# A transformer layer with routed experts: tokens chosen in token layout, gates taken straight from the tanh, norms on VectorE

**Profiler page.** The page is one execution under the profiler, slowest core; times in us unless marked ns, Lnnn a source line. Parts: engine busy times, 40 slices in busy tenths (PEclk is TensorE's granted clock), DMA queues, the critical chain, the costliest instruction groups (busy, mean ns, idle before and its releaser), DMA issues.

```text
span 114.6 us, 2476 instructions
## 1 busy us (share of the span) xinstructions
PE 105.1 (92%) x839; PEld 82.5 (72%) x839; DVE 80.6 (70%) x222; ACT 72.2 (63%) x177; POOL 59.1 (52%) x122
## 2 busy tenths in 40 slices
PE   5999999999899999999899985899999999999930
PEld 2663443855686576978688875799899999988930
DVE  0079859698998967975777676879433499878730
ACT  4022559899999968796963246996479655228500
POOL 7028991045571990369798988888610000006900
PEclk9999999999999999999999999999999999999996
DMA  3899999791000000000000000000000000000012
GB/s 93 315 410 423 423 435 367 283 410 74 0 3 9 3 0 0 0 6 0 0 0 0 6 0 0 0 0 6 0 0 0 6 6 0 0 0 6 6 47 59
DMA packets 3281, 9.72 MB, mean 85 GB/s; under 512 B 576, under 2 KB 1728, under 8 KB 2496
## 3 DMA queue, kind: packets, MB, share of 16 engines
q1 hardware_dynamic: 2976, 9.25, 20.5%
q10 hardware_dynamic: 288, 0.26, 0.8%
HBM read 9.25 MB, written 0.26 MB: 83 GB/s over the span
## 4 chain that ended last, share of the span: by engine, by line
PE 35%; DVE 18%; POOL 17%; ACT 14%; issue 6%; DMA 4%; SPq 1%; POOLq 0%; DVEq 0%; ACTq 0%
ACT probs L603 6%; PE turn_ps L1047 4%; DMA x_sb<-in_x 4%; PE score_ps L932 4%; PE turn_ps L943 4%; PE head_ps L954 4%; PE score_ps L1029 4%; PE misc_ps L975 3%; DVE won L1466 3%; DVE work L1469 3%; PE score_ps L1069 3%; PE misc_ps L866 3%; DVE wsum L1251 2%; POOL rstd L430 2%; POOL causal_b L403 2%
## 5 line engine op out<-in xcount | busy, mean ns | idle before, releaser
L491 POOL TENSOR_TENSOR probs<-probs,rinv 128x512 f32<-128x512 f32 x16 | 16.3, 1039 | 11.8 <-DVE rinv L1357 11.8
L603 ACT ACTIVATE probs<-score_ps,negmax 128x128 f32<-128x128 f32 x64 | 17.8, 408 | 1.9 <-PE turn_ps L943 1.1
L1029 PE MATMUL score_ps<-xfT,w_sb 128*128 128x128 f32 x128 | 16.6, 277 | 0.1
L1029 PEld LDWEIGHTS score_ps<-xfT,w_sb 128*128 128x128 f32 x128 | 15.3, 192 | 0.4 <-ACT probs L673 0.3
L497 POOL TENSOR_SCALAR ctx_sb<-ident,gate 128x128 f32<-128x128 f32 x8 | 4.7, 607 | 20.5 <-DVE gate L1546 20.5
L673 ACT ACTIVATE probs<-score_ps 128x512 f32<-128x512 f32 x16 | 9.2, 593 | 8.3 <-PE score_ps L1029 8.3
L1344 DVE TENSOR_REDUCE negmax<-score_ps 128x4 f32<-128x512 f32 x16 | 10.3, 680 | 1.3 <-PE score_ps L932 1.3
L1355 DVE TENSOR_REDUCE rsum<-probs 128x4 f32<-128x512 f32 x16 | 10.7, 666 | 0.0
L943 PE MATMUL turn_ps<-ident,probs 128*128 128x128 f32 x64 | 9.2, 278 | 0.4 <-ACT probsT L611 0.3
L943 PEld LDWEIGHTS turn_ps<-ident,probs 128*128 128x128 f32 x64 | 7.0, 141 | 2.8 <-issue 1.8
L954 PE MATMUL head_ps<-probsT,v_sb 128*64 128x128 f32 x128 | 8.8, 279 | 0.0
(11 more groups left out here) (191 smaller groups left out, 226.9 us busy)
## 6 DMA issues: line engine op xcount, KB each, us to landing
ctx_sb<-in_ctx SPq DMA_DIRECT2D x4, 1024.0 KB, 10.9
w_sb<-in_w SPq DMA_DIRECT2D x2, 1024.0 KB, 18.1
wq_sb<-in_w_q SPq DMA_DIRECT2D x1, 512.0 KB, 5.7
wv_sb<-in_w_v SPq DMA_DIRECT2D x1, 512.0 KB, 10.5
wo_sb<-in_w_o SPq DMA_DIRECT2D x1, 512.0 KB, 14.7
ctxk_sb<-in_ctx_k ACTq DMA_DIRECT2D x2, 128.0 KB, 2.9
wk_sb<-in_w_k SPq DMA_DIRECT2D x2, 128.0 KB, 3.0
x_sb<-in_x SPq DMA_DIRECT2D x1, 256.0 KB, 4.7
```

The costliest lines, as they stand in the source:

```text
L491: nc.gpsimd.tensor_tensor(probs[:, i % PB], probs[:, i % PB], rinv[:, i, :].unsqueeze(2).to_broadcast([P, 4, T]), ALU.mult).then_inc(scale ...
L603: a = nc.scalar.activation(probs[:, i % PB, j, :], score_ps[i % 4][:, j * T:(j + 1) * T], ACT.Exp, bias=negmax[:, i, j:j + 1])
L1029: mm = nc.tensor.matmul(score_ps[k % 2][:, (2 * e2 + f) * T:(2 * e2 + f + 1) * T], w1_sb[:, 2 * ep + e2, f * P:(f + 1) * P], xfT[:, b, :], ...
```

**Old kernel.**

| what | value |
|---|---|
| time, median of 3 runs | 116.16 us (116.09 to 116.9) |
| profiled execution: its time / its span | 116.39 us / 114.6 us |
| TensorE busy | 105.1 us (92%) |
| VectorE busy | 80.6 us (70%) |
| ScalarE busy | 72.2 us (63%) |
| GpSimd busy | 59.1 us (52%) |
| chain that ended last | PE 35%, DVE 18%, POOL 17%, ACT 14%, issue 6%, DMA 4% |
| granted TensorE clock, mean | 0.99 |

**Computes.**

```python
x = x + attention(layernorm(x), ctx) @ w_o              # causal, so only the first 128 keys count

V = layernorm(x)                                         # second block
K = exp(V @ Wk1.T + bk1);  Q = sigmoid(V @ Wq1.T + bq1)
O_ar = cumsum(K * V) / (cumsum(K) + 1e-6) * Q
K2 = sigmoid(0.02 / sqrt(D) * (shift(V) @ Wk2.T + bk2))  # shift: one token later
S2 = cumsum(K2 * (V - shift(O_ar)))
O_ma = S2 * shift(Q * 0.02 / sqrt(D))
x = x + (O_ar + O_ma) @ Wproj.T + bproj

xt = layernorm(x)                                        # third block, 512 tokens
probs = softmax(xt @ Wg)                                 # 512 x 8
sel = each expert's 64 tokens of highest probability (ties: the lowest index)
expert_of = best of the experts that chose the token, or of all if none did (ties: the lowest)
x = x + probs[expert_of] * (gelu(xt @ W1[expert_of]) @ W2[expert_of])
```

**Change tried.**

- The gates are not made from the tanh by a pass of their own: products take `tanh + 1` with a factor of one half elsewhere. Four passes per sequence leave GpSimd, two come to VectorE.
- The norms of the second and third block are applied by VectorE with mean and 1/std, no longer by ScalarE with a shift that GpSimd computes.
- Chosen tokens are marked in token layout: the lowest winning probability of each expert is broadcast to all partitions by TensorE, and the rank among equal probabilities is a sum of small products with triangular and full matrices of ones.
- The diagonals of sequence 1 are made by GpSimd (0 to 4) and ScalarE (5 to 7).
- The result is stored in two transfers, one issued by SyncE (sequences 0, 1), one by ScalarE (2, 3).
- The order of the steps of all engines is another, the 16 copies of turned probabilities are split 4 and 12 between VectorE and ScalarE (before 7 and 9), and PSUM banks are assigned anew.

```diff
-        TURN_DVE = (1, 3, 4, 6, 9, 13, 14)
-        TURN_ACT = (0, 2, 5, 7, 8, 10, 11, 12, 15)
+        TURN_DVE = (0, 4, 8, 11)
+        TURN_ACT = (1, 3, 2, 5, 6, 7, 9, 10, 12, 13, 14, 15)
...
 # GpSimd
-            def norm_factors(b, m, var, r, sh, mv_done, var_done, rstd_done, shift_done):
-                pool.wait_ge(mv_done, since(mv_done) + b + 1)
-                nc.gpsimd.tensor_scalar(var[:, b:b + 1], m[:, b, 1:2], EPS_LN, None, ALU.add).then_inc(var_done, 1)
+            def norm_factors(b, m, r, var_done, rstd_done):
                 pool.wait_ge(var_done, since(var_done) + b + 1)
-                nc.gpsimd.tensor_tensor(r[:, b:b + 1], var[:, b:b + 1], minus_half[:, 0:1], ALU.pow).then_inc(rstd_done, 1)
-                pool.wait_ge(rstd_done, since(rstd_done) + b + 1)
-                nc.gpsimd.tensor_scalar(sh[:, b:b + 1], m[:, b, 0:1], r[:, b:b + 1], -1.0, ALU.mult, ALU.mult).then_inc(shift_done, 1)
+                nc.gpsimd.tensor_tensor(r[:, b:b + 1], m[:, b, 1:2], minus_half[:, 0:1], ALU.pow).then_inc(rstd_done, 1)
...
-            def gate_levels(b):
-                nc.gpsimd.tensor_scalar(Q_sb[:, b], tq_sb[:, b], 0.5, 0.5, ALU.mult, ALU.add).then_inc(Q_done, 1)
-                nc.gpsimd.tensor_scalar(K2_sb[:, b], tk_sb[:, b], 0.5, 0.5, ALU.mult, ALU.add).then_inc(K2_done, 1)
-                nc.gpsimd.tensor_tensor(QK2_sb[:, b], Q_sb[:, b], K2_sb[:, b], ALU.mult).then_inc(QK2_done, 1)
-            def sums_by_gates(b):
-                nc.gpsimd.tensor_tensor(SQK2_sb[:, b], KVc_sb[:, b], QK2_sb[:, b], ALU.mult).then_inc(SQK2_done, 1)
-            def shifted_products(b):
-                nc.gpsimd.tensor_tensor(K2V_sb[:, b, 0:T - 1], K2_sb[:, b, 0:T - 1], xaT[:, b, 1:T], ALU.mult).then_inc(K2V_done, 1)
-                nc.gpsimd.tensor_tensor(SQ_sb[:, b], KVc_sb[:, b], Q_sb[:, b], ALU.mult).then_inc(SQ_done, 1)
-                nc.gpsimd.tensor_scalar(Q2_sb[:, b], Q_sb[:, b], LEAK / D ** 0.5, None, ALU.mult).then_inc(Q2_done, 1)
-            def post_oar(b):
-                nc.gpsimd.tensor_tensor(Oar_sb[:, b], SQ_sb[:, b], Kc_sb[:, b], ALU.mult).then_inc(Oar_done, 1)
+            def twice_second_gate(b):
+                nc.gpsimd.tensor_scalar(K2_sb[:, b], tk_sb[:, b], 1.0, None, ALU.add).then_inc(K2_done, 1)
+                nc.gpsimd.tensor_tensor(K2V_sb[:, b, 0:T - 1], K2_sb[:, b, 0:T - 1], xaT[:, b, 1:T], ALU.mult).then_inc(K2V_done, 1)
+            def leaking_gate(b):
+                c = LEAK / D ** 0.5 / 4
+                nc.gpsimd.tensor_scalar(Q2_sb[:, b], tq_sb[:, b], c, c, ALU.mult, ALU.add).then_inc(Q2_done, 1)
...
 # ScalarE
-            def norm2(b):
-                nc.scalar.activation(xa_sb[:, b], x1_sb[:, b], ACT.Identity, bias=shift2[:, b:b + 1],
-                                     scale=rstd2[:, b:b + 1]).then_inc(ln2_out[b], 1)
...
+            def write_out():
+                for b in OUT_SCALAR:
+                    act.wait_ge(y_step[b], since(y_step[b]) + NE - PE_EXPERTS[b] + (1 if PE_EXPERTS[b] else 0))
+                a, z = OUT_SCALAR[0], OUT_SCALAR[-1] + 1
+                act.dma_start(out[a:z].rearrange("b t d -> t b d"), y_sb[:, a:z]).then_inc(stored, 16)
...
 # TensorE
-            def post_picks():
-                for n in range(2):
-                    t = nc.tensor.transpose(pick_ps[:, n * ROWS:(n + 1) * ROWS], sel[:, n * T:(n + 1) * T],
-                                            ident[0:ROWS, 0:ROWS])
-                t.then_inc(selT_ps, 1)
+            def spread_least():
+                pe.wait_ge(least_done, since(least_done) + 1)
+                nc.tensor.transpose(least_bank[:, 0:NE], least[:, 0:1].to_broadcast([NE, P]), ident[0:NE, 0:NE]).then_inc(least_ps, 1)
+            def rank_ties():
+                pe.wait_ge(ties_done, since(ties_done) + 1)
+                nc.tensor.matmul(rank_bank[:, 0:B * NE], least[:, 1:2].to_broadcast([NE, P]),
+                                 less[:].rearrange("p b e -> p (b e)"), start=True, stop=False, skip_group_check=True)
+                pe.wait_ge(eq_done, since(eq_done) + 1)
+                nc.tensor.matmul(rank_bank[:, 0:B * NE], until[:], tie[:].rearrange("p b e -> p (b e)"),
+                                 start=False, stop=False, skip_group_check=True)
+                for b in range(1, B):
+                    m = nc.tensor.matmul(rank_bank[:, b * NE:B * NE], ones_b[:], tie[:, 0:B - b].rearrange("p b e -> p (b e)"),
+                                         start=False, stop=(b == B - 1), skip_group_check=True)
+                m.then_inc(rank_ps, 1)
...
+                hidden(15)
+                spread_least()
                 answer(10)
+                rank_ties()
                 answer(11)
                 answer(12)
                 answer(13)
-                post_picks()
-                hidden(15)
                 answer(14)
                 answer(15)
+                combine(2, 0)
+                combine(2, 1)
+                combine(1, 0)
...
 # VectorE
+            def add_eps(b, m, mv_done, var_done):
+                nc.vector.tensor_scalar(m[:, b, 1:2], m[:, b, 1:2], EPS_LN, None, ALU.add).then_inc(var_done, 1)
+            def post_weighted(b):
+                nc.vector.scalar_tensor_tensor(SQ_sb[:, b], tq_sb[:, b], 1.0, KVc_sb[:, b], ALU.add, ALU.mult).then_inc(SQ_done, 1)
+            def post_oar(b):
+                nc.vector.scalar_tensor_tensor(Oar_sb[:, b], SQ_sb[:, b], 0.5, Kc_sb[:, b], ALU.mult, ALU.mult).then_inc(Oar_done, 1)
...
-                done(nc.vector.tensor_scalar(sel_eq[:], probE[:], least[:, 0:1], 0.0, ALU.is_equal, ALU.add, accum_out=ties[:]))
-                done(nc.vector.tensor_tensor(least[HALF:HALF + NE, 1:2], least[0:NE, 1:2], ties[0:NE], ALU.subtract))
-                done(nc.vector.tensor_tensor_scan(tie_rank[:], ones_e[:], sel_eq[:], 0.0, ALU.mult, ALU.add))
-                done(nc.vector.scalar_tensor_tensor(tie_rank[:], tie_rank[:], least[:, 1:2], sel_eq[:], ALU.is_le, ALU.mult))
-                nc.vector.scalar_tensor_tensor(sel[:], probE[:], least[:, 0:1], tie_rank[:], ALU.is_gt, ALU.add).then_inc(sel_done, 1)
+            def mark():
+                dve.wait_ge(least_ps, since(least_ps) + 1)
+                nc.vector.tensor_tensor(by_half(tie[:]), prob_in_order, per_expert(least_bank[:, 0:NE]), ALU.is_equal).then_inc(eq_done, 1)
+                nc.vector.tensor_tensor(by_half(above[:]), prob_in_order, per_expert(least_bank[:, 0:NE]), ALU.is_gt).then_inc(route_step, 1)
```

More of the change, by code:

```diff
@@ L193, in perceiver_layer @@
         veq = sb("veq", [P, B, NE])
[L194 to L197, removed]
+        onward = sb("onward", [P, B, NE])
+        first = sb("first", [P, B, NE])
+        best = sb("best", [P, B, NE])
         gate = sb("gate", [P, B, NE])
@@ L221, in perceiver_layer @@
[L221 to L230, removed]
+            ln1_var ln1_rstd ln1_out ln1_T xnT_ready proj proj_act proj_dve scores maxes probs_done sums
@@ new lines, in perceiver_layer @@
+            ctx_squared w_squared ksum_done wsum_done bound_ps bound_step flag_ready g_room g_ctx g_staged
+            g_qk_ps g_qk g_scores_ps g_masked g_max g_values g_exp g_turned g_turned_sb g_pv g_rec g_head""".split()
+        s = {n: sem(n) for n in names}
+        (ld_x, ld_wv, ld_wq, ld_wo, ld_attn, ld_ffn1, ld_ffn2, stored, consts_ident, consts_done, zero_done,
+         ln1_stats, ln1_mv, ln1_var, ln1_rstd, ln1_out, ln1_T, xnT_ready, proj, proj_act, proj_dve, scores,
+         maxes, probs_done, sums, rsums, scaled, probs_T, pt_act, pt_dve, headsT_ps, headsT_done, attn_ps,
+         x1_done, ln2_stats, ln2_mv, ln2_var, ln2_rstd, x1b_done, ln2_T, kq_ps, K_done, tq_done, tk_done,
+         Q2_done, K2_done, K2V_done, hb_done, KV_done, Kc_done, KVc_done, Krec_done, SQ_done, Oar_done,
+         Oma0_done, S2_done, proj_ps, x2_done, ln3_stats, ln3_mv, ln3_var, ln3_rstd, ln3_T, logits_ps,
+         lmax_done, lexp_done, lrec_done, probE_ps, top_step, least_done, ties_done, least_ps, eq_done,
+         rank_ps, route_step, gates_done, h1_ps, gelu_done, h2_ps, ctx_squared, w_squared, ksum_done,
+         wsum_done, bound_ps, bound_step, flag_ready, g_room, g_ctx, g_staged, g_qk_ps, g_qk, g_scores_ps,
+         g_masked, g_max, g_values, g_exp, g_turned, g_turned_sb, g_pv, g_rec, g_head) = [s[n] for n in names]
@@ L235, in perceiver_layer @@
         diag_done = [sem(f"diag_done{i}") for i in range(3)]
+        diag_act = sem("diag_act")
+        K2O_done = [sem(f"K2O_done{b}") for b in range(B)]
+        Oma_done = [sem(f"Oma_done{b}") for b in range(B)]
         combined = [sem(f"combined{i}") for i in range(3)]
@@ L300, in perceiver_layer @@
         rows_ps = (misc_ps, misc_ps, misc_ps, head_ps)
[L301 to L307, removed]
+        turn2_ps = (misc_ps, misc_ps, head_ps, misc_ps)
+        gate_ps = (misc_ps, misc_ps, head_ps, head_ps)
+        mix_ps = (misc_ps, misc_ps, head_ps, misc_ps)
+        turn3_ps = (misc_ps, misc_ps, misc_ps, head_ps)
```

(138 more changed lines are left out.)

445 lines of the change are left out of this document (196 added, 249 removed).

**Estimate beforehand.** The prediction took TensorE to bound the kernel. Its terms, -1.0 us idle time, -0.7 us combining, +0.5 us ranking and -0.3 us transfer, summed to -1.5 us, giving 114.6 us, between 112.6 and 116.8 us.

**After the run.** Change in run time: -1.5%.

The kernel after takes 114.34 us (113.99 to 114.58), the kernel before on the same chip 116.12 us (116.06 to 116.9): a ratio of 0.9846, 95% interval 0.9809 to 0.9884, so 1.78 us or 1.5% faster. The profiled execution of after took 114.22 us; its span is 112.2 us, before 114.6 us.

What follows compares the result with a forecast made beforehand.

Steps and rivals of the forecast that it cites:

- half of the idle time between 62 and 80 us back: Middle stage, 62 to 80 us: moving passes from GpSimd to VectorE returns about half of TensorE's 2.03 us idle, -1.0 us.
- The gates 1.5 us sooner: Selection: gates, ready at about 104 us, come some 1.5 us sooner; alone no gain, as TensorE's experts end at 104.70 us.
- Combining without waits: Combining stretch, 104.70 to 109.80 us: 20 products need 4.4 us when nothing waits, -0.7 us.
- The ranking costs TensorE 0.5 us: Selection: ranking the marked tokens on TensorE adds an estimated 0.5 us to that engine.
- The halved transfer: End of kernel: halving the last transfer, behind the last sum ending at 110.32 us, gives perhaps -0.3 us.
- The way to end slower: Attention: orders and ScalarE copies delay TensorE; middle stage: VectorE becomes the chain; about 118 us; slower by over 1%: 0.18.

**Why the prediction was right or wrong.**

The forecast of 114.6 us, faster, met the measured 114.34 us. That the number fits is in part luck: the sum of -1.5 us was nearly right, but its largest term had the wrong cause and the wrong place, and a gain of about the same size, for which the sum had no term, stood in its stead.

**The main cause.** The gain comes mainly from the new orders of the steps in attention. With these orders alone in the kernel before (with the split of copies that belongs to them, and the norm and the input of sequence 0 on VectorE, where those orders have them), the old gates, selection, diagonals and transfer left as they were, the kernel took 114.43 us, 0.9895 of before (0.9858 to 0.9931), where the whole change gives 0.9846 (0.9809 to 0.9884). With these orders and the split alone undone in the kernel after, it took 115.82 us, 1.0002 of before. Order and split were not parted. In the traces the place is the stretch from the second to the third output projection: TensorE needs 9.91 instead of 10.89 us for the same products. Its weight loads stand still there for 1.28 instead of 2.15 us. Named waits explain little of this: one of 0.61 us for the norm of sequence 1, ahead of which its turn no longer stands, became one of 0.48 us ahead of weighted values. Gaps of 0.17 to 0.19 us between groups of products, seven before and four after, explain more; the profile shows no wait for them, and why the new order has fewer was not taken apart. What was saved reached the end: from the third projection to the first expert block TensorE took 10.28 us before and 10.25 us with the orders alone. The two tests do not add up: undoing the orders takes the whole gain, while the orders alone give 1.2 of 1.8 us by the ratios, whose intervals overlap. What the rest of the change adds, at most some 0.6 us, was seen only together with the new orders.

**The step that failed: half of the idle time between 62 and 80 us back, -1.0 us, because GpSimd is relieved.** GpSimd's load there did fall, 16.09 to 8.93 us, and TensorE's idle time did not, 2.03 and 2.08 us. From the third output projection to the first expert block 0.14 us was gained. TensorE's waits in that stretch, 1.53 us before, were 1.37 us after; the longest, 0.90 us for a sequence normalized by ScalarE, became one of 0.73 us for one normalized by VectorE. GpSimd's place in the chain of waits was read as its price; but with the old gates on GpSimd and only the new attention orders the first expert block came as soon behind the second output projection (20.16 us) as in the kernel after (20.05 us). The relief is not idle either: with the gates put back on GpSimd in the new order of the middle stage the kernel took 116.46 us, and 115.71 us with the sums on VectorE, since norm factors and sums then wait behind them. It is a condition of that order, not a gain over before.

**The gates 1.5 us sooner move nothing by themselves: right within the noise.** With the old selection put back the kernel took 114.27 us, 0.9873 of its before against 0.9846. The gates came 2.97 us earlier, but only 0.91 us of this is the shorter selection (1.19 us against the kernel with the old selection put back), the rest an earlier start.

**Combining without waits, -0.7 us: right for the stretch.** In the chain it fell from 5.09 us (104.70 to 109.79) to 4.48 us, -0.61 us; counted to the end of the last sum, from 5.76 to 4.95 us. In the kernel before GpSimd made eight diagonals one after the other, 104.08 to 108.77 us, and TensorE met them; after, the gates come 2.2 us ahead of the first product and GpSimd makes five. Most of it comes with the earlier gates: with the diagonals shared and the old selection the stretch was still 5.57 us. In the total time this gain was not shown by itself: with the orders of attention undone combining was as short, 4.96 us, and the kernel no faster than before.

**The ranking costs TensorE 0.5 us: too high a little.** Broadcast and ranking take 0.15 and 0.52 us in the chain, and the two transposes that they replace took 0.31 us, so +0.36 us net. **The halved transfer, -0.3 us: right in the span**, 4.28 to 4.04 us from the end of the last sum to the end of the span. But time less span of the profiled executions rose from 1.79 us (116.39 less 114.6) to 2.02 us (114.22 less 112.2), so that no gain in the time is shown.

**The way to end slower: the orders and 12 copies on ScalarE would make TensorE wait in attention.** The opposite came about. ScalarE's load between 36 and 56 us fell from 16.71 to 15.63 us, and the orders were the gain. The forecast had counted the new orders as a risk and given them no term in the sum, as TensorE's 19.60 busy of 20 us looked full. That share hid the gaps: in the stretch of the gain the same products showed 10.46 us busy before and 9.60 us after.

**What to carry to other kernels.**

A stage in which an engine looks 96% busy (10.46 of 10.89 us) can still give back a microsecond when its fixed order is changed: compare how long the same set of instructions takes between two common points, not its busy share. For TensorE the idle time of the weight loads showed the gaps (2.15 us) that the busy time of the matmuls hid (0.43 us idle). An engine's share of the chain of waits is no price; before an engine is relieved, see whether the engine that sets the end was waiting for it there, and for how long. And an order is one thing across all engines: with TensorE's old list of 13 steps among the others' new ones the stretch took 11.65 us, with all old 10.99 us, with all new 9.91 us.

**What the runs showed of the hardware.**

The granted clock of TensorE fell to half in the middle stage of some executions, with no change of the program. In the profiled execution of the kernel after with the old attention orders, TensorE was busy 0.47 to 0.91 of each microsecond from 67 to 71 us, and then (windows of one microsecond: stretch, length, busy time of TensorE, its weight loads, VectorE, ScalarE and GpSimd with counts, granted clock, DMA share, GB/s):

```profile
71.00:72.00 1.00, 1.00 (x6) 1.00 (x6) 0.41 (x2) 0.00 (x0) 0.92 (x3) 0.50 0.00 0
72.00:73.00 1.00, 1.00 (x7) 1.00 (x6) 0.42 (x1) 0.75 (x3) 0.43 (x2) 0.50 0.00 0
73.00:74.00 1.00, 1.00 (x7) 1.00 (x6) 0.81 (x3) 0.98 (x2) 0.92 (x3) 0.50 0.00 0
74.00:75.00 1.00, 1.00 (x11) 1.00 (x10) 0.29 (x1) 0.99 (x2) 0.84 (x3) 0.93 0.00 0
```

At 0.50 the engine gets through 6 or 7 matmuls in a microsecond instead of 11. The first expert pair took 2.97 us (72.01 to 74.98) instead of 1.95 us; with the gates ahead of it, 1.55 instead of 0.89 us, some 1.7 us were lost. The Trainium skill, page "TensorE: Matmul & The Clock Gate", section "What's actually happening", has two levels, 1.2 and 2.4 GHz, with activity releasing the higher; the rows agree with the levels, 0.50 and 1.00. The kernel after had a sparse stretch as well, busy 0.52, 0.82 and 0.28 between 66 and 69 us, and kept the full clock in its profiled execution, so what decides it stays open here. Single executions give no clean price. Of the kernel with TensorE's 13 steps put back, four with a mean granted clock of 0.984 or 0.985 took 116.9 to 117.3 us and five with 0.997 or more 115.6 to 116.3 us, but one with 1.000, whose start was late by 1.2 us, took 117.2 us. With the gates put back on GpSimd, three with 0.985 took 116.03, 116.15 and 116.81 us, the seven others, with 0.991 or more, 116.12 to 117.95 us.

Halving the last transfer cut its time to landing from 3.4 us (256 KB) to 1.9 us (128 KB, issued by SyncE; the half issued earlier by ScalarE took 2.6 us), but the span behind the last sum by only 0.24 us (4.28 to 4.04 us). What fills the rest of that end was not taken apart.
